# A two-pass expert kernel: z on ScalarE and relu on VectorE in the first pass

### What does this kernel compute?

```python
x = x + gnn(layernorm(x), adj)            # aggregation by adj, then h = tanh(a @ Wx + h @ Wh + b) over 128 positions
z = layernorm(x)                          # (x - mean) / sqrt(var + 1e-5)
top, idx = top_k(z @ gate_w + gate_b, 2)  # 16 experts, two for each token
w = softmax(top)
moe = sum over the two: w_i * (relu(z @ w1[e_i] + b1[e_i]) @ w2[e_i] + b2[e_i])   # 128 -> 256 -> 128
x = x + layernorm(z + moe) * gamma + beta
```

### What does the change do?

The spare value of a row becomes `C_SHIFT` = -mean * (1/sqrt), made by one VectorE instruction for each pair of quads, behind the last instruction of the 1/sqrt chain. In the first pass ScalarE makes z as Identity(x * (1/sqrt) + shift), both from the row; VectorE takes both parts c of relu; TensorE's second product waits for `e_r0` alone. ScalarE's list in a quad of the first pass is then z of G + 1, two weights of G + 1, the copy of the turn of G + 1, two more weights. In the second pass the work of each engine and its order stay; its wait for `e_r1` counts from the second pass on, as ScalarE's first relu is now there.

```diff
-C_MEAN, C_RSTD, C_W1, C_W2, C_TOKEN, C_POS1, C_POS2, C_SPARE = range(P, P + 8)
+C_MEAN, C_RSTD, C_W1, C_W2, C_TOKEN, C_POS1, C_POS2, C_SHIFT = range(P, P + 8)
...
+            def shift(p):
+
+                dve.wait_ge(s_r2, p + 1)
+                v.scalar_tensor_tensor(out=two(p, C_SHIFT), in0=two(p, C_MEAN), scalar=-1.0, in1=two(p, C_RSTD),
+                                       op0=ALU.mult, op1=ALU.mult)
...
             dve.wait_ge(r_c, 1)
+            dve.wait_ge(s_row, 1)
             link(v.memset(hot[:, :, 0:2 * NE], 0.0))
...
                 pair(ou_1, p)
+                pair(shift, p)
...
                     if not (isinstance(G, int) and G < 1):
                         pe.wait_ge(e_acc, n - 1)
-                    if not r:
+                    if r:
+                        pe.wait_ge(e_r1, n - 2 * NQUAD + 1)
+                    else:
                         pe.wait_ge(e_r0, n + 1)
-                    pe.wait_ge(e_r1, n + 1)
...
                         if r == 0 or q < 2:
                             act.wait_ge(e_r0, 2 * G - 2)
-                        act.wait_ge(e_r1, 2 * G - 2)
+                        else:
+                            act.wait_ge(e_r1, 2 * (G - NQUAD) - 2)
...
-                def relu(r, G, u, h):
+                def zed(G, u):
+
+                    act.wait_ge(e_ld[u], loads_of(G))
+                    for j in range(QUAD):
+                        i = a(R[:, u, j, C_Z:C_Y], R[:, u, j, 0:P], ACT.Identity,
+                              scale=R[:, u, j, C_RSTD:C_RSTD + 1], bias=R[:, u, j, C_SHIFT:C_SHIFT + 1])
+                    i.then_inc(e_z, 1)
+
+                def relu(G, u, h):
...
-                    for c in range(2) if r else range(1, 2):
+                    for c in range(2):
...
+                def quad_0(q, G, u, last):
+                    if q == 0:
+                        e = experts(0, q)
+                        for j in range(QUAD):
+                            weights(0, q, G, u, j, e)
+                        loads(0)
+                        zed(G, u)
+                        turn_out(G, u)
+                    if last:
+                        return
+                    e = experts(0, q + 1)
+                    v = (u + 1) % RING
+                    zed(G + 1, v)
+                    weights(0, q + 1, G + 1, v, 0, e)
+                    weights(0, q + 1, G + 1, v, 1, e)
+                    turn_out(G + 1, v)
+                    weights(0, q + 1, G + 1, v, 2, e)
+                    weights(0, q + 1, G + 1, v, 3, e)
...
             def _(dve):
                 v = nc.vector
                 dve.wait_ge(r_w, 16 * 6)
-
-                def zed(r, G, u):
-
-                    dve.wait_ge(e_ld[u], loads_of(G))
-                    for j in range(QUAD):
-                        i = v.tensor_scalar(R[:, u, j, C_Z:C_Y], R[:, u, j, 0:P],
-                                            R[:, u, j, C_MEAN:C_MEAN + 1], R[:, u, j, C_RSTD:C_RSTD + 1],
-                                            ALU.subtract, ALU.mult)
-                    i.then_inc(e_z, 1)
 
                 def relu(G, u, h):
...
-                    for k in range(2):
-                        for s, lo, m in parts(G):
-                            at = k * P + lo
-                            to = hs[:, h, 0, at:at + m] if m == P else hm[:, h, s, 0, at:at + m]
-                            i = v.tensor_scalar(to, ps_h[0][h][:, at:at + m],
-                                                wr[:, u % 2, s, 2 * h + k, F:F + 1], 0.0, ALU.add, ALU.max)
+                    for c in range(2):
+                        for k in range(2):
+                            for s, lo, m in parts(G):
+                                at = k * P + lo
+                                to = hs[:, h, c, at:at + m] if m == P else hm[:, h, s, c, at:at + m]
+                                i = v.tensor_scalar(to, ps_h[c][h][:, at:at + m],
+                                                    wr[:, u % 2, s, 2 * h + k, F + c:F + c + 1], 0.0, ALU.add, ALU.max)
                     i.then_inc(e_r0, 1)
...
                     if r == 0 and q == NPURE:
                         dve.wait_ge(e_mix, 3)
-                    if start and r == 0:
-                        zed(r, G, u)
-                    if not last and r == 0:
-                        zed(r, G + 1, (u + 1) % RING)
                     if not r:
                         relu(G, u, 0)
```

More of the change, by code:

```diff
@@ L321, in _ @@
                    channel_multiplier=1).then_inc(s_fv, 1)
-            g.memset(st[:, :, :, C_SPARE], 0.0).then_inc(s_row, 1)
+            g.memset(st[:, :, :, C_SHIFT], 0.0).then_inc(s_row, 1)
             def single(q):
@@ L1244, in experts @@
                     return e + numbers(act, et_act[0:1, r, at + QUAD:at + 2 * QUAD]) if mixed(q) else e
-                def quad(r, q, G, u, last):
-                    start = isinstance(q, int) and q == 0
+                def quad_0(q, G, u, last):
[16 more added lines that the diff above has]
+                    weights(0, q + 1, G + 1, v, 3, e)
@@ L1248, in quad, with quad_1 @@
+                def quad_1(q, G, u, last):
+                    start = q == 0
                     if start:
-                        e = experts(r, q)
+                        e = experts(1, q)
                         for j in range(QUAD):
-                            weights(r, q, G, u, j, e)
-                        loads(r)
+                            weights(1, q, G, u, j, e)
+                        loads(1)
                         turn_out(G, u)
-                    if r == 0 and q == NPURE:
+                    if q == NPURE:
@@ L1255, in quad @@
                         act.wait_ge(e_mix, 3)
-                    e = None if last else experts(r, q + 1)
+                    e = None if last else experts(1, q + 1)
                     v = (u + 1) % RING
-                    relu(r, G, u, 0)
-                    if r == 1 and not start:
+                    relu(G, u, 0)
+                    if not start:
                         root(G - 1, 0)
                     if not last:
-                        weights(r, q + 1, G + 1, v, 0, e)
-                        weights(r, q + 1, G + 1, v, 1, e)
@@ L1264, in quad @@
-                    relu(r, G, u, 1)
+                        weights(1, q + 1, G + 1, v, 0, e)
+                        weights(1, q + 1, G + 1, v, 1, e)
+                    relu(G, u, 1)
                     if not last:
                         turn_out(G + 1, v)
-                        weights(r, q + 1, G + 1, v, 2, e)
-                        weights(r, q + 1, G + 1, v, 3, e)
-                    if r == 1 and not start:
+                        weights(1, q + 1, G + 1, v, 2, e)
+                        weights(1, q + 1, G + 1, v, 3, e)
@@ L1270, in quad @@
+                    if not start:
                         root(G - 1, 1)
-                    if last and r == 1:
+                    if last:
                         root(G, 0)
                         root(G, 1)
+                def quad(r, q, G, u, last):
+                    if r:
+                        quad_1(q, G, u, last)
+                    else:
+                        quad_0(q, G, u, last)
                 passes(act, quad)
```

### Where does the old version spend its time?

The page is one execution under the profiler, slowest core; times in us unless marked ns, Lnnn a source line. Parts: engine busy times, 40 slices in busy tenths (PEclk is TensorE's granted clock), DMA queues, the critical chain, the costliest instruction groups (busy, mean ns, idle before and its releaser), DMA issues. The chain is left out here.

```text
span 657.8 us, 17197 instructions
## 1 busy us (share of the span) xinstructions
PE 530.7 (81%) x4138; PEld 473.7 (72%) x4138; DVE 507.3 (77%) x2508; ACT 407.2 (62%) x1342; POOL 459.5 (70%) x525
## 2 busy tenths in 40 slices
PE   1676698989999851699999999940899999999990
PEld 0565576667777640499999999940699999899890
DVE  4899279999999986388888888720289889889862
ACT  1899765546555510366666666610589989989970
POOL 8766307777777777477777777777077777777775
PEclk9989999989888955699999999985899999999996
DMA  8999923665545214479876565442997766664110
GB/s 212 253 285 293 255 65 105 204 216 164 158 118 126 72 53 123 103 229 347 252 231 204 197 199 190 157 154 92 308 345 250 227 198 202 203 201 143 50 53 15
DMA packets 112316, 119.26 MB, mean 181 GB/s; under 512 B 18281, under 2 KB 96829, under 8 KB 112224
## 3 DMA queue, kind: packets, MB, share of 16 engines
q1 hardware_dynamic: 92768, 73.55, 39.9%
q0 software_dynamic: 17152, 43.03, 17.9%
q10 hardware_dynamic: 2304, 1.64, 0.8%
HBM read 66.51 MB, written 53.77 MB: 183 GB/s over the span
## 5 line engine op out<-in xcount | busy, mean ns | idle before, releaser
L230 POOL DMA_INDIRECT out_dram<-R x136 | 134.5, 989 | 58.5 <-issue 34.7
L230 POOL DMA_INDIRECT rows_by_second<-R x136 | 137.8, 1013 | 49.6 <-issue 34.5
L230 POOL DMA_INDIRECT rows_by_first<-st x128 | 125.8, 983 | 63.8 <-issue 35.7
L1137 PE MATMUL bank<-xT,wr 128*128 128x128 f32 (+1 forms) x1152 | 155.0, 279 | 8.3 <-ACT xT L1205 8.3
L1157 PE MATMUL bank<-W,hs 128*128 x1024 | 156.2, 288 | 0.0
L1137 PEld LDWEIGHTS bank<-xT,wr 128*128 128x128 f32 x1152 | 140.6, 193 | 14.7 <-ACT xT L1205 14.7
L1230 ACT ACTIVATE hs<-bank,wr 128x128 f32<-128x128 f32 x384 | 113.1, 366 | 60.0 <-PE bank L1137 54.9
L1157 PEld LDWEIGHTS bank<-W,hs 128*128 128x128 f32 x1024 | 134.5, 191 | 3.0
L1311 DVE SCALAR_TENSOR_TENSOR R<-bank,R 128x128 f32<-128x128 f32 x272 | 82.3, 344 | 57.5 <-PE bank L1157 57.1
L1215 ACT COPY wr<-W1b 128x258 f32 x288 | 103.4, 423 | 0.0
L593 ACT ACTIVATE HT<-bank,bcol 128x128 f32<-128x128 f32 x128 | 47.0, 367 | 67.0 <-PE bank L495 65.9
(11 more groups left out here) (171 smaller groups left out, 896.1 us busy)
## 6 DMA issues: line engine op xcount, KB each, us to landing
R<-rows_by_second SPq DMA_DIRECT2D x124, 196.0 KB
R<-rows_by_first SPq DMA_DIRECT2D x124, 68.0 KB
xq<-in_x_dram SPq DMA_DIRECT2D x32, 256.0 KB, 4.0
aq<-in_adj_dram SPq DMA_DIRECT2D x32, 256.0 KB, 4.6
x2r<-in_x_dram SPq DMA_DIRECT2D x32, 256.0 KB, 2.8
rows_by_second<-filler SPq DMA_DIRECT2D x2, 1568.0 KB, 7.4
rows_by_second<-filler SPq DMA_DIRECT2D x16, 196.0 KB
rows_by_second<-R POOLq DMA_INDIRECT x136
```

The costliest lines, as they stand in the source:

```text
L230: return nc.gpsimd.indirect_dma_start(dst, bass.IndirectOffsetOnAxis(ap=idx, axis=0), src, None, bounds_check=limit[n], oob_is_err=False)
L1137: i = mm(ps_h[c][h][:, at:at + n], wr[:, u % 2, s, j, c * P:(c + 1) * P], xT[:, u % 2, j * P + lo:j * P + lo + n], start=True, stop=True)
```

### What were the times without the change?

| what | before |
|---|---|
| median of 3 runs | 661.0 us (659.37 to 661.31) |
| the profiled execution, its own time | 659.54 us |
| its span, first to last instruction | 657.8 us |
| busy share TensorE, its weight loads | 81%, 72% |
| busy share VectorE, ScalarE, GpSimd | 77%, 62%, 70% |
| mean granted TensorE clock | 0.926 |

### What happened to the run time?

The edit hardly moved the run time (-0.49%).

The changed kernel takes 658.0 us (median of 8 runs, 655.88 to 659.60) against 661.0 for the kernel before (8 runs, 659.37 to 664.03). The ratio is 0.9951, 95% interval 0.9932 to 0.9971: 3.2 us faster, between 1.9 and 4.5. The forecast was 656.6 in a range of 653.3 to 660.9. Sign and range held; the gain forecast was 4.4, and the likeliest case had one condition, a held clock, that was not met in most of the profiled executions.

The account below looks back on a forecast made before the run. GpSimd's scatters were taken to bound the first pass. Shift +0.2, start -2.4 and scatter pace -2.2 sum to -4.4 us, profiled 659.5 to 655.1; the median stands 1.5 above, giving 656.6 us, range 653.3 to 660.9.

Parts of the forecast that it names:

- the likeliest case: Whole kernel: the forecast itself, 656.6 us, with TensorE's clock held at 2.4 GHz at the first pass's start; chance 0.42.
- What bounds the pass: First pass: GpSimd's 136 scatters, 178.9 us, set its length; TensorE looks like the bound but has 0.67 us cover per quad.
- The shift: First stage: 16 small VectorE instructions take at most 3.2 of VectorE's 3.7 us in hand; cost +0.2 us.
- relu and z in steady state: First pass, each quad: VectorE's work goes from 4.18 to 4.12 us, ScalarE's copies fit; effect on time 0.
- z's price at the start: First pass's start: four z on ScalarE in 1.28 us, giving the turn 1.4 us earlier; the skill's estimate was 1.6.
- The clock held: First pass's start: TensorE idles 0.7 us, its clock stays at 2.4 GHz, first scatter at 278.5 for 280.98, -2.4 us.
- the rival's 1.0: First pass's start: the clock falls again, gaining about 1.0 us instead of 2.4; total 658.0 us, chance 0.20.
- The pace: First pass's scatters: beta's addition catches one in 17, none slowed by z; 3.3 of 5.5 us lost remain, -2.2 us.
- The second pass: Second pass: keeps its work, only wait counts are written otherwise; effect 0.
- The sum: Whole kernel: +0.2 - 2.4 - 2.2 = -4.4 us, for a median of 656.6 us.
- signs of being wrong: First scatter at 280 or later, a long one every ten, mid-pass gaps on TensorE not VectorE, or VectorE draining behind GpSimd.
- The slower rival: First pass: VectorE becomes the bound at 5.39 us a quad against the scatters' 5.26; +2.2 us, 663.2, chance 0.09.

### Why was the prediction right or wrong, point by point?

- **What bounds the pass: right.** Freed scatters shorten it one for one (178.9, 177.2, 173.5), and TensorE, busy for 20.00 of 20 us in the changed kernel too, never sets it.
- **The shift: right on VectorE, wrong in sign.** It was to take 3.2 us of VectorE's hand; it took 3.1 (3.75 to 0.68). It was to cost the stage 0.2; the stage became 0.6 shorter, 183.5 us with the shift alone. The 127 steps of the first stage's scatters took 162.95 us in place of 163.51: 16 scatters over 0.985 us in the trace before, 8 after. All 14 profiled executions agree: the nine with the shift take 162.9 to 163.1 us with 8 to 10 such scatters, the five without it 163.4 to 163.7 with 15 to 18. The step that failed is that the shift was taken as able only to delay these scatters; it also moves VectorE's work against them, and fewer are held up. That the order of the two beats does this is read from these counts; no delay of another length was tried.
- **relu and z in steady state: right in time, not in VectorE's work.** The quad is 4.45 us (337.35 to 359.58 is five), as forecast. VectorE's work in a quad was to fall from 4.18 to 4.12 us; it rose from 3.88 (372.34 to 385.68, three quads) to 3.97 (337.35 to 381.81, ten). The forecast adds up groups that overlap each other. As VectorE is not the bound, the time does not feel it. What was not seen is that relu's move, taken alone, changes the beat and costs 3.2 to 3.6 us of scatters (182.1 against 178.9 and 178.5); with z gone it costs 0.2 to 1.1 (177.2 and 177.0 against 176.8 and, in a second execution, 176.1).
- **z's price at the start: too low.** Four copies were taken at 1.28 us from a copy with a scale alone; with scale and bias from the row they take 1.65. The turn comes 7.0 us after the block's end in place of 8.1: 1.1 earlier (second execution 0.8), not 1.4. Four undisturbed z on VectorE take 1.10, less than ScalarE's 1.65: by the times in the section on the result, the move gains only because GpSimd's copies stretch VectorE's first two. The prediction asked besides whether the first z had waited for GpSimd and not for its load: on ScalarE it starts 5.3 and 5.6 us after the block's end, on VectorE 5.4 and 5.6, so it was the load. The Trainium skill, ScalarE: Activation LUTs, section What ACT_TABLE_LOAD costs, had led to the estimate of 1.6; the trace agrees, 1.65.
- **The clock held: the step that missed.** The chain behind the turn came as forecast where it held (first matmul to first scatter 275.61 to 281.01, 5.4 us; forecast 273.1 to 278.5, the same), and the start gained 2.1 to 2.4 in place of 2.4. TensorE was to idle 0.7 us ahead of the turn; it idled 1.60 and 1.18. And the clock was taken as held from the second pass's start, one row, and it fell in the second execution, as in most with three warming matmuls. Then the start gains 0.6 to 0.8, the rival's 1.0.
- **The pace: right in mechanism, a little large.** Seventeen scatters in five quads, 22.23 us, none of 1.07: as worked out. 1.4 to 1.9 us were gained of 2.2. Left over are 3.67 us against 3.3 forecast (107 times 0.030 is 3.2, a slip of 0.1), as three scatters are held up before the beat settles (283.59, 305.81 and 315.25) and one behind it (432.73).
- **The second pass: right.** The rest is 197.7 and 197.8 us, against 197.9 and 198.4.
- **The sum.** With a held clock -0.6 - 2.2 - 1.7 = -4.5, beside the forecast -4.4; with a fallen one -0.6 - 0.8 - 1.7 = -3.1. The runs say -3.2, the forecast's rival 658.0. That most runs have the fallen clock fits both the time and the 2 of 10, but only profiled executions show the clock, so for the other runs it is inferred. Of the prediction's signs of being wrong one came in both executions, a first scatter at 280 or later (281.01 and 281.26). The load stage, which the change leaves alone, was 2.7 and 1.4 us longer there; without that they stand at 278.3, near the 278.7 forecast, and at 279.9, with the fallen clock.
- **The slower rival: refuted** for its place. VectorE at 20.00 of 20 us in the kernel with relu alone does not bound the pass; its beat does harm.

### What carries over to other kernels?

Where a queue of equal steps (here 136 scatters) sets the end, moving work on another engine pays only through what it does to those steps; look for the steps that are longer than the rest and see what they start beside. One operand in another memory removed 3.7 us of hold-ups that the whole move of z and relu had only thinned out, and it cost one small matmul. A gain that hangs on a state of the chip at one place should be looked at in more than one profile before it is called the change's own: here the second execution took away 1.5 of the 2.1 us.

### What did the runs show of the hardware that was not expected?

- An addition of 0.68 us with both inputs in SBUF holds back only an indirect DMA whose issue starts inside its first part: starts 0.05 to 0.36 us in last 1.17 to 1.48, starts from 0.60 on 0.97, and those logged 0.06 ahead to 0.00 in also 0.97. Those caught end as if let go about 0.55 us after the addition's start, as the earlier trace rows had it. In the kernel with relu alone some are logged 0.01 to 0.02 ahead of the addition and last 1.53 to 1.54, so the edge at 0 is not sharp in these records.
- VectorE's z, from SBUF to SBUF, lasts 0.93 to 1.20 us beside one of GpSimd's copies of 1.03 and 0.33 without; z on ScalarE takes 0.48 to 0.49 beside the same copies.
- TensorE's clock at the same place of the same kernel held in one execution and fell in the next. The Trainium skill, TensorE: Matmul & The Clock Gate, section Part 1: The HAM clock gate, says that the chip's check of TensorE's activity runs freely and does not begin anew with the kernel; the 2 of 10 agree with that, but no run here shows the check itself.
- The load and aggregation stage, untouched, varied by 2.7 us between profiled executions (81.0 to 83.8), nearly as much as the whole gain.
